# Moving a network's layers from behind the lookups to ahead of the pair products

### Which function is being tuned?

```python
e = jnp.stack([tbl_0[ids[:, 0]], tbl_1[ids[:, 1]], ..., tbl_26[ids[:, 26]]], axis=1)   # 2048 x 27 x 128
inter = jnp.einsum('bfd,bgd->bfg', e, e).reshape(B, 27 * 27)[:, TRIL_IDX]              # pairs i > j
z = jnp.concatenate([r_bottom_mlp_out, inter], axis=1)
h = jnp.concatenate([z, r_bottom_mlp_out], axis=1)
h = jnp.maximum(h @ W_top1 + b_top1, 0.0)      # 607 -> 512
h = jnp.maximum(h @ W_top2 + b_top2, 0.0)      # 512 -> 256
y = h @ W_top3                                 # 256 -> 1
```

### What was edited?

GpSimd no longer waits on the progress of the lookups ahead of groups 1 to 3 of a half; the waits ahead of group 0 and group 4 stay. In the sync engine's queue the fourth table's load moves ahead of the identity matrix and of the second list of ids. On TensorE, layer 2 and blocks 3 and 0 of layer 1 move from behind the lookups to between the transposes and the gram: in even halves layer 2 of the tile before and block 2, in odd halves blocks 3, 0 and 1 and then layer 3. The last two halves keep their order. ScalarE's two relus of layer 1 and its copy of y follow.

```diff
@@ gpsimd
-                    if h >= 2 and g > 0:
-
-                        if g == 1:
-                            n = AFTER[h - 2][0]
-                            pool.wait_ge(masks_used, entries_to(n) - n + 3)
-                        else:
-                            reached = {2: ("lookup", AFTER[h - 2][0], LOOKUPS[AFTER[h - 2][0]][0][-1]),
-                                       3: ("lookup", AFTER[h - 2][-1], LOOKUPS[AFTER[h - 2][-1]][0][-1]),
-                                       4: ("transpose", h - 1, NG - 2)}[g]
-                            pool.wait_ge(col_full[NUMBER[reached] % BANKS], NUMBER[reached] // BANKS + 1)
+                    if h >= 2 and g == NG - 1:
+
+                        n = transpose_fill(h - 1, NG - 2)
+                        pool.wait_ge(col_full[n % BANKS], n // BANKS + 1)
@@ sync
             load_table(SPLITS[2])
+            load_table(SPLITS[3])
+            sp.dma_start(ident[:, :], ident_d).then_inc(ident_loaded, 16)
             load_hot_ids(1)
-            sp.dma_start(ident[:, :], ident_d).then_inc(ident_loaded, 16)
-            load_table(SPLITS[3])
@@ scalar
                 if h % 2 == 0 and h >= 4:
                     relu2(h // 2 - 2)
                 elif h >= 3:
-                    if h >= 5:
+                    if h == LAST:
                         copy_y(h // 2 - 2)
+                    else:
+                        relu1(h // 2 - 1, 1)
                     relu1(h // 2 - 1, 0)
+                    if 5 <= h < LAST:
+                        copy_y(h // 2 - 2)
...
-                if h % 2 == 0:
+                if h == LAST - 1:
                     relu1(h // 2 - 1, 1)
@@ tensor
                 if h % 2 == 0:
+                    if h >= 4:
+                        layer2(h // 2 - 2)
...
                     layer1(h // 2 - 1, (2,))
                 elif h >= 3:
+                    layer1(h // 2 - 1, (3, 0, 1))
                     if h >= 5:
                         layer3(h // 2 - 2)
-                    layer1(h // 2 - 1, (1,))
                 multiply_pairs(h)
                 for n in AFTER[h]:
                     look_up(n)
-                if h % 2 == 0:
-                    layer1(h // 2 - 1, (3, 0))
-                elif h >= 3:
-                    layer2(h // 2 - 1)
+            layer1(TILES - 2, (3, 0))
```

### What did one profiled run look like?

The page is one execution under the profiler, slowest core; times in us unless marked ns, Lnnn a source line. Parts: engine busy times, 40 slices in busy tenths (PEclk is TensorE's granted clock), DMA queues, the critical chain, the costliest instruction groups (busy, mean ns, idle before and its releaser), DMA issues.

```text
span 390.7 us, 9144 instructions
## 1 busy us (share of the span) xinstructions
PE 353.2 (90%) x3637; PEld 300.2 (77%) x3637; DVE 268.2 (69%) x386; ACT 167.3 (43%) x371; POOL 273.1 (70%) x284
## 2 busy tenths in 40 slices
PE   0589985968999999999999999999999999996976
PEld 0586775847888888888888888888888979894866
DVE  2799797487777897879686997879695867541200
ACT  3246732305453614527272606335363536363323
POOL 4778877777777777777777777777777777776010
PEclk9989998898999999999999999999999999999889
DMA  7997344951323243252423143442323332322000
GB/s 208 239 241 179 113 121 114 241 174 57 101 85 86 65 139 84 80 165 62 123 57 94 55 139 80 114 133 65 103 70 80 73 107 61 98 64 60 2 20 2
DMA packets 20738, 40.56 MB, mean 104 GB/s; under 512 B 7256, under 2 KB 11428, under 8 KB 20696
## 3 DMA queue, kind: packets, MB, share of 16 engines
q1 hardware_dynamic: 11376, 21.17, 19.9%
q0 software_dynamic: 8960, 18.22, 17.1%
q10 hardware_dynamic: 360, 0.59, 0.5%
HBM read 36.86 MB, written 0.01 MB: 94 GB/s over the span
## 4 chain that ended last, share of the span: by engine, by line
PE 67%; DMA 8%; POOL 6%; DVE 5%; SPq 5%; issue 4%; ACT 3%; DVEq 2%; ACTq 1%; POOLq 0%
PE col_bank L789 27%; PE gram_bank L826 12%; PE mlp_bank L849 9%; PE col_bank L809 7%; PE mlp_bank L882 6%; POOL rows L367 6%; PE mlp_bank L845 3%; DVE mask L677 3%; DMA x<-in_tbl 3%; DMA w<-in_tbl 2%; DMA hot_i<-in_hot_ids 2%; DVEq L683 2%; SPq L417 2%; DVE mask L680 1%; ACTq L629 1%
## 5 line engine op out<-in xcount | busy, mean ns | idle before, releaser
L367 POOL DMA_INDIRECT rows<-in_tbl,idx x272 | 265.2, 975 | 86.2 <-issue 75.0
L789 PE MATMUL col_bank<-mask,parts 125*128 125x512 f32 (+3 forms) x736 | 163.8, 380 | 17.1 <-DVE mask L677 15.0
L789 PEld LDWEIGHTS col_bank<-mask,parts 125*128 125x128 f32 x736 | 131.4, 194 | 44.1 <-DVE parts L717 11.3
L677 DVE TENSOR_SCALAR mask<-hot_i,rowid 125x1029 fp32r<-125x1029 int32 (+6 forms) x144 | 152.4, 1058 | 14.4 <-PE col_bank L789 3.7
L536 ACT ACTIVATE pairs<-gram_bank 26x208 f32<-26x208 f32 x162 | 56.4, 348 | 32.3 <-PE gram_bank L826 22.8
L826 PEld LDWEIGHTS gram_bank<-eT 128*58 128x58 f32 x2048 | 59.1, 136 | 9.1 <-issue 6.5
L826 PE MATMUL gram_bank<-eT 128*58 128x52 f32 x2048 | 61.8, 221 | 3.5 <-ACT pairs L536 2.0
L505 ACT ACTIVATE eT<-eH 128x256 f32<-128x256 f32 (+1 forms) x62 | 41.9, 781 | 52.6 <-DVE eH L693 50.9
L701 DVE COPY eT<-col_bank 128x384 f32<-128x384 f32 (+1 forms) x35 | 21.7, 622 | 45.1 <-PE col_bank L809 44.8
L711 DVE COPY pairs<-gram_bank 26x208 f32<-26x208 f32 x94 | 34.3, 365 | 21.3 <-PE gram_bank L826 16.7
L809 PE MATMUL col_bank<-ident,rows 128*128 128x128 f32 x272 | 38.7, 279 | 9.4 <-DMA rows<-in_tbl,idx 3.8
(11 more groups left out here) (39 smaller groups left out, 76.4 us busy)
## 6 DMA issues: line engine op xcount, KB each, us to landing
hot_i<-in_hot_ids SPq DMA_DIRECT2D x11, 516.0 KB
rows<-in_tbl,idx POOLq DMA_INDIRECT x272
pairs<-in_tbl SPq DMA_DIRECT2D x5, 448.0 KB
hot_i<-in_hot_ids SPq DMA_DIRECT2D x7, 256.0 KB
hot_i<-in_hot_ids SPq DMA_DIRECT2D x2, 512.0 KB
bottom<-in_bottom SPq DMA_DIRECT2D x8, 128.0 KB
x<-in_tbl SPq DMA_DIRECT2D x2, 448.0 KB
x<-pairs SPq DMA_DIRECT2D x16, 39.0 KB
```

What stands on the lines that cost most here:

```text
L367: pool.indirect_dma_start(out=rows_of(h, g)[:, i * D:(i + 1) * D], out_offset=None, in_=tables[GATHERED_TABLES[f]], in_offset=bass.Indirec ...
L677: last = nc.vector.tensor_scalar(mask_of(0), ids, row_of(ks[0], c), None, ALU.is_equal)
L789: last = nc.tensor.matmul(col_bank[fill % BANKS][:, 0:size], parts[k][0:ROWS, part, c * D:(c + 1) * D], mask[0:ROWS, entry % MASKS, at:at ...
```

### How fast was the old version?

| | |
|---|---|
| median of 3 runs | 391.66 us (390.67 to 393.76) |
| profiled execution: its own time / its span | 392.87 us / 390.7 us |
| granted TensorE clock, mean | 0.972 |
| TensorE busy | 353.2 us (90%) |
| GpSimd busy | 273.1 us (70%) |
| VectorE busy | 268.2 us (69%) |
| ScalarE busy | 167.3 us (43%) |
| 272 gathers (L367) | 265.2 us busy, mean 975 ns |
| 736 lookup products (L789) | 163.8 us busy |

### What happened to the run time?

The kernel now needs 5.5% more time.

| | before | after |
|---|---|---|
| median of 10 runs | 391.83 us (389.97 to 395.03) | 416.4 us (410.96 to 419.81) |
| ratio | | 1.0553, 95% interval 1.0494 to 1.0611 |
| profiled execution: its own time / its span | 392.87 / 390.7 us | 415.47 / 413.4 us |
| granted TensorE clock, mean | 0.972 | 0.963 |

The change makes the kernel 5.5% slower, some 21.7 us (0.0553 times 391.83). The ratios compare fast executions with fast ones, while the medians hold slower ones too (four of the ten after, whose time is over 1.5% above the fastest; the medians alone would give 1.063), and of the profiled executions only that of the kernel with the new order alone, further down, is one of the slower.

A forecast was written before the change was run, and what follows sets the result against it. The prediction took GpSimd and TensorE to bound the kernel together. Some 25 us of stalls, less 3.5, 3.8 and perhaps 2 us, was put at 14 and taken as 12: 403.5 us, between 393.5 and 411.

The forecast's parts named there:

- the three waits taken from GpSimd: GpSimd's gathers: no gap is longer than 0.3 us, so removing these waits was expected to gain nothing.
- the chain and the length of one stall: Behind the longer lookups: masks, VectorE's copy, ScalarE's placing and its copy of transposed groups delay the transposes by 2.8 us.
- the sum of the stalls: Transposes left without layers ahead of them in halves 2 to 13: some 25 us of TensorE stalls in all.
- Behind the shorter lookups: Transposes after the lookups with the earlier end: the same reckoning gave a stall of 1.4 to 1.7 us.
- 3.5 us of gain ahead of the gram: Layers moved ahead of the gram hide short waits for copies, 0.3 us each, about 3.5 us over the halves.
- price for the clock behind the stalls: TensorE's work after the stalls: the prediction's sum held no term for a lower clock.
- the last step of the sum: The total of all terms was put at 14 us, then taken as 12 because copies may overlap better than reckoned.
- what the end gives back: At the end: 3.8 us of TensorE's slack waiting for gathered rows, and perhaps 2 us of other gains.
- the earlier fourth table: Loading this table sooner, together with a shorter idle time at the end, was expected to gain perhaps 2 us.

### Why the time rose, and why the prediction of it was too low

**The main cause.** The change takes away the block of layers (3.5 us) between TensorE's lookups and its transposes. Those layers had hidden that VectorE empties the last lookup's bank late, because its program makes two masks (2.7 us) first, and that ScalarE copies transposed groups only behind its placing, which waits for that copy. Bare, the transposes wait at the third group, in some halves at the second, for VectorE (up to 2.3 us, 15.6 us in 12 waits) and at a later group for ScalarE (up to 0.9 us, 8.4 us in 12 waits); one wait of each kind, ahead of half 2's gram, the kernel before had too. Between the gram of half 2 and that of half 14 TensorE's idle time goes from 0.9 to 21.3 us and the clock from 1.00 to 0.97, which costs 6.4 us more. The proof is in the runs: with the new order alone the kernel took 415.3 us against 416.4 for the whole change; with the whole change and all five masks made behind the transposes 394.8, of which some 6 us come from a stall ahead of half 2 that the kernel before has too; with the whole change and only ScalarE's placing moved behind its copies 401.6; with both edits 390.6; the kernel before takes some 392.

**Right: GpSimd.** The prediction said that the three waits taken from GpSimd cost nothing, as it never stood longer than 0.3 us (which holds for the trace but for 3.6 us at the start, for the ids, and 12.3 us at the end, behind its last gather). With the waits and the queue changed alone the ratio was 1.0002 (0.9961 to 1.0044).

**Right: the chain and the length of one stall.** It reckoned that behind the longer lookups the transposes lose 2.8 us, in the order mask, copy, placing, copy. The trace after has 1.82 + 0.87 = 2.7 us there.

**Too high: the sum of the stalls.** Over twelve halves it made that some 25 us; the idle time rose by 20.4 us. Behind the shorter lookups the prediction had 1.4 to 1.7 us, and the trace has 0.65 to 1.2; the last two longer ones, with fewer columns, gave 2.0 and 1.4 us.

**Wrong: 3.5 us of gain ahead of the gram.** It credited the layers ahead of the gram with hiding 0.3 us of short waits a half. TensorE's matrix unit had only 0.9 us of idle time in all of the middle stretch, so there was no 3.5 us to win, and the gap of 0.33 us ahead of the gram, in the weight loads, is still there.

**Wrong: no price for the clock behind the stalls.** This is the largest term that failed: the sum put it at nothing, and it is 6.4 us. It was not paid in every half: in the middle stretch the work ran slow behind three of the twelve stalls, those behind the lookups of halves 5, 8 and 9, by about 1.5, 1.8 and 3.0 us against the same work at full speed. The stretch behind the last of them shows it. In the timeline after, behind half 9's lookups, come two gaps and then layer 2:

```profile
278.23 0.52 PE L807 MATMUL col_bank<-ident,rows 128*128 128x128 f32 x3 [2.05 <-DVE eH L691]
279.63 1.51 PE L807 MATMUL col_bank<-ident,rows 128*128 128x128 f32 x6 [0.88 <-ACT eT L493]
280.94 5.91 PE L880 MATMUL mlp_bank<-h,w 128*128 128x256 f32 x16
```

and the window over that layer 2, with the granted clock third from the end:

```profile
281.20:286.90 5.70, 5.70 (x18) 4.59 (x17) 3.67 (x3) 0.49 (x2) 3.07 (x4) 0.62 0.16 46
```

The clock is 0.62 on average, so most of it at the lower level of 1.2 GHz, and the layer takes 5.9 us where it takes 3.6. The Trainium skill, "TensorE: Matmul & The Clock Gate", section "What's actually happening", says that the gate passes fewer clock pulses according to how busy the array has recently been; the trace agrees here, with 2.9 us of idle time in the 5.8 us ahead of this layer (275.15 to 280.94). But gaps of nearly that size were also followed by full speed. Behind half 4's lookups the clock stayed at 1.00 (from 157.80 to 162.00 us) and two matmuls took their usual 0.60 us:

```profile
155.75 0.52 PE L807 MATMUL col_bank<-ident,rows 128*128 128x128 f32 x3 [1.82 <-DVE eH L691]
157.15 0.85 PE L807 MATMUL col_bank<-ident,rows 128*128 128x128 f32 x6 [0.88 <-ACT eT L493]
157.83 0.60 PE L843 MATMUL mlp_bank<-bottom,w 128*128 128x256 f32 x2
```

Why some stalls were followed by a slow layer and others not, the runs leave open.

**Wrong: the last step of the sum.** The terms that it named, 25 less 3.5, 3.8 and 2, leave 15.7 us; it wrote 14, and then took 12 on a guess that the copies would overlap better, 3.7 us less in all. The stalls did come out some 4 us below its 25, but that was more than made up: by the clock, by the 3.5 us that could not be won, and by a start that came later where it was expected earlier. The terms, measured: 20.4 us of idle time and 6.4 us of clock in the middle, 2.85 us later at half 2, less 6.9 us at the end, 22.7 us in all. It had forecast 403.5 us with 411 as its upper bound, and 416.4 came.

**Half right: what the end gives back.** It counted 3.8 us of slack and perhaps 2 us of other gains. The last stretch gave 6.9 us, since the wait for the last gathers went and with it the low clock behind it (layer 2 there took 5.31 us before, 3.62 after; two blocks of layer 1 behind a later wait of 2.5 us, present in both, took 1.49 us each before and 0.83 after). The other gain, from the earlier fourth table, is not seen: the gram of half 0 starts at 40.3 and 40.9 us in the traces of the two kernels with the old queue, and between 41.9 and 43.9 us in those of the five kernels that had the new one.

**A row not read.** The kernel before held the bare case once: behind the lookups of half 1 no layers stood yet. Its timeline there:

```profile
88.44 0.52 PE L809 MATMUL col_bank<-ident,rows 128*128 128x128 f32 x3 [2.29 <-DVE eH L693]
89.85 1.51 PE L809 MATMUL col_bank<-ident,rows 128*128 128x128 f32 x6 [0.89 <-ACT eT L499]
91.16 1.06 PE L845 MATMUL mlp_bank<-bottom,w 128*128 128x256 f32 x2
```

The two waits, 2.29 and 0.89 us, are the pair that stands behind the longer lookups of later halves after the change (1.82 and 0.87, 2.05 and 0.88 us), and the matmuls behind them are slow (1.06 us for two that take 0.60 in later halves). This row would have shown the stall without any reckoning, and that slow work can follow it.

**Open.** How much of the 2.85 us by which half 2 comes later is the queue's and how much differs from one execution to the next was not settled: with the new order and the old queue half 2's gram was late as well (96.9 us against 93.8). How much of VectorE's later masks is cure and how much a gain of its own is open too, as they were not tried in the kernel before. And the kernel with all masks behind the transposes and ScalarE's placing behind its copies is 0.7% faster than the kernel before (ratio 0.9932, 0.9896 to 0.9969); where that comes from was not tried, and the two profiled executions, 390.5 and 390.7 us long, do not show it.

### What carries over to other kernels?

Independent work that stands between a producer and the reuse of its buffers may be there as cover: before it is moved, look up when the engines that empty the buffers are done, counted from the last product, and whether the next fills of the same ring can bridge that. If it has to move, move with it the work of those engines that delays the emptying; one number in VectorE's order brought the loss from 5.5% to 0.4%, though a good quarter of that (6 of 21.6 us) came from a stall that was there before the change. And look in the trace for a place where the cover is already missing, such as the first rounds of a loop: its waits are of the kind that the change can bring to the other rounds.

### What did the runs show of the hardware?

- Two gaps of TensorE close to one another, 2.05 and 0.88 us, were followed by a granted clock of 0.62 over the next 5.7 us. A single gap of 2.05 us, in the kernel with only ScalarE's placing moved, was followed by 0.72 over 4.7 us (272.80 to 277.50).
- The length of a gap alone did not decide it. In the kernel after, gaps of 1.82 and 0.87 us were followed by a layer 2 of 4.46 us behind half 5's lookups, and 1.82 and 0.88 us by full speed behind half 4's. In the kernel with all masks behind the transposes and ScalarE's placing behind its copies, a wait of 2.96 us was followed by a layer 2 of 3.62 us at a clock of 1.00, and one of 2.42 us by 4.69 us at 0.77. Behind the shorter lookups, with a first gap of up to 1.05 us, there was no fall after the change.
- A wait can cost TensorE more than its length: the 3.18 us for the last gathers in the kernel before is followed by a layer 2 of 5.31 us in place of 3.6. With GpSimd's waits and the queue changed alone TensorE came 6.6 us later to half 14's gram, met neither that wait nor the slow layer, and the kernel took as long as before.
